# Moving the projections of batches 2 and 3 beside the routing of batches 0 and 1 in an attention and mixture-of-experts block

### What does this kernel compute?

```python
# attention: x (4, 512, 256), context (4, 512, 512) holds extra keys and values
qkv = (layernorm(x) @ w_qkv.T)                       # -> q, k, v, 16 heads of 16
k = concat([extra_k, k]); v = concat([extra_v, v])   # 1024 keys
attn = softmax((q * D ** -0.5) @ k.T)
x = x + tanh(g_xattn) * ((attn @ v) @ w_proj.T + b_proj)

# feed-forward: top 2 of 8 experts, at most 256 tokens per expert and choice
xf = layernorm(x)
scores = softmax(xf @ router_w)
expert_weights, top_experts = top_k(scores, 2)
for k in range(2):
    # the first `capacity` tokens of each expert, in order of token number
    xe = tokens_of(xf, top_experts[:, k])
    y = gelu(xe @ w1) @ w2                           # scattered back to their tokens
    out = out + y * expert_weights[:, k][:, None]
x = x + tanh(g_ffn) * (out + bias)
```

### What does the change do?

The projection of batch 2 is moved from steps 11 to 31 to steps 36 to 96, where that of batch 3 stood, and the projection of batch 3 is moved 64 steps further on. The load of a batch's first group is issued at the thirteenth step of a group instead of the second. The load of the first expert's weights moves from step 150 to 166, since its buffers overlap those of the projection. The normalising of batch 3 waits for the scatters of batch 0, which read the same tile `xd`.

```diff
@@ steps_at
-    if behind and s == 1 and g + 3 < NGROUP:
+    if behind and s == (12 if g % G == 1 else 1) and g + 3 < NGROUP:
         yield "load", g + 3
@@
 PROJECT_AT = {
-    2: {2: ["ctx_load"], 8: ["ctx_cut"], 9: ["ctx_store"], 11: ["xn"], 15: ["xn_t0"], 17: ["xn_t1"], 19: ["prj_m0"],
-        21: ["prj_m1"], 24: ["lo_q"], 25: ["prj_m2"], 27: ["prj_m3"], 28: ["lo_k", "qk_store"], 29: ["prj_v0"],
-        31: ["prj_v1"]},
-    3: {40: ["ctx_load"], 42: ["ctx_cut"], 43: ["ctx_store"], 46: ["xn"], 52: ["xn_t0"], 54: ["xn_t1"],
+    2: {2: ["ctx_load"], 8: ["ctx_cut"], 9: ["ctx_store"], 36: ["xn"], 56: ["xn_t0"], 58: ["xn_t1"],
         PERIOD + 14: ["prj_m0"], PERIOD + 16: ["prj_m1"], PERIOD + 17: ["prj_m2"], PERIOD + 19: ["prj_m3"],
-        PERIOD + 24: ["lo_q"], PERIOD + 25: ["lo_k", "qk_store"], PERIOD + 30: ["prj_v0"], PERIOD + 32: ["prj_v1"]}}
+        PERIOD + 24: ["lo_q"], PERIOD + 25: ["lo_k", "qk_store"], PERIOD + 30: ["prj_v0"], PERIOD + 32: ["prj_v1"]},
+    3: {104: ["ctx_load"], 108: ["ctx_cut"], 109: ["ctx_store"], 122: ["xn"], 2 * PERIOD + 2: ["xn_t0"],
+        2 * PERIOD + 4: ["xn_t1"], 2 * PERIOD + 14: ["prj_m0"], 2 * PERIOD + 16: ["prj_m1"],
+        2 * PERIOD + 17: ["prj_m2"], 2 * PERIOD + 19: ["prj_m3"], 2 * PERIOD + 24: ["lo_q"],
+        2 * PERIOD + 25: ["lo_k", "qk_store"], 2 * PERIOD + 30: ["prj_v0"], 2 * PERIOD + 32: ["prj_v1"]}}
-WEIGHTS_AT = 150
+WEIGHTS_AT = 166
@@ normalise(b)
                 if b == 2:
                     pool.wait_ge(xnT_ready, 4)
                 else:
-                    pool.wait_ge(misc_free, turn.at())
+                    for k in range(TOPK):
+                        pool.wait_ge(scattered[k], QT * 16)
```

### What did one profiled run look like?

How to read it: one execution, slowest core, us unless ns; L and a number is a source line. 1 busy time by engine, 2 the same in 40 slices (tenths; PEclk the granted TensorE clock), 3 DMA queues, 4 the chain that set the end, 5 groups by cost and what they waited for, 6 DMA issues and landing times.

```text
span 690.9 us, 13301 instructions
## 1 busy us (share of the span) xinstructions
PE 656.9 (95%) x5068; PEld 390.6 (57%) x5068; DVE 464.2 (67%) x700; ACT 441.9 (64%) x790; POOL 274.4 (40%) x361
## 2 busy tenths in 40 slices
PE   8989999999999999999999999997799999999993
PEld 6535334333435333443334444367698899889983
DVE  7888865989668999689997883034346445644540
ACT  2424866888667888777887787852257545754550
POOL 6162513160245360270711444322354475456533
PEclk9999999999999999999999999999999999999997
DMA  7699537487156464175533001130715454636012
GB/s 258 212 176 263 164 49 213 71 190 135 36 66 183 61 143 70 26 169 70 119 77 38 2 2 38 56 122 16 231 17 172 91 141 130 174 66 166 11 19 30
DMA packets 48765, 73.85 MB, mean 107 GB/s; under 512 B 6796, under 2 KB 31989, under 8 KB 48712
## 3 DMA queue, kind: packets, MB, share of 16 engines
q1 hardware_dynamic: 41992, 63.52, 37.8%
q0 software_dynamic: 6720, 9.61, 7.0%
HBM read 46.33 MB, written 27.36 MB: 107 GB/s over the span
## 4 chain that ended last, share of the span: by engine, by line
PE 72%; DVE 12%; POOL 7%; issue 3%; ACT 2%; DMA 2%; SPq 0%; POOLq 0%; DVEq 0%
PE ps L1419 18%; PE ps L1439 15%; PE ps L1588 13%; PE ps L1600 12%; DVE mx L1042 6%; PE ps L1327 3%; PE ps L1333 2%; PE ps L1278 2%; PE ps L1482 2%; POOL xd L717 1%; POOL xd L651 1%; ACT pexp L879 1%; PE ps L1449 1%; DVE stats L981 1%; PE ps L1473 1%
## 5 line engine op out<-in xcount | busy, mean ns | idle before, releaser
L1042 DVE TENSOR_REDUCE mx<-ps 128x1 f32<-128x1024 f32 x256 | 310.3, 1223 | 60.3 <-PE ps L1278 59.0
L879 ACT ACTIVATE pexp<-ps 128x512 f32<-128x512 f32 x512 | 278.0, 598 | 48.9 <-PE ps L1419 40.6
L1419 PE MATMUL ps<-q,k 50*128 50x512 f32 x512 | 190.8, 447 | 0.0
L1278 PE MATMUL ps<-k,q 48*128 48x512 f32 x512 | 185.0, 445 | 4.0 <-DVE mx L1042 3.5
L1439 PE MATMUL ps<-pexp,v_ones 128*32 128x256 f32 x2048 | 163.4, 391 | 4.7 <-ACT o_t L885 2.3
L1419 PEld LDWEIGHTS ps<-q,k 50*128 50x128 f32 x512 | 78.1, 184 | 94.6 <-ACT pexp L879 53.9
L1439 PEld LDWEIGHTS ps<-pexp,v_ones 128*32 128x32 f32 x2048 | 40.8, 108 | 95.6 <-issue 74.6
L945 ACT ACTIVATE hid<-ps 128x512 f32<-128x512 f32 x64 | 38.4, 600 | 87.7 <-PE ps L1588 81.2
L1278 PEld LDWEIGHTS ps<-k,q 48*128 48x128 f32 x512 | 76.2, 184 | 16.3 <-DVE mx L1042 12.0
L1600 PE MATMUL ps<-w_hi,hid_hi 128*128 128x256 f32 x256 | 72.6, 284 | 0.0
L1241 DVE TENSOR_TENSOR hid_lo<-hid,hid_hi 128x512 fp32r<-128x512 f32 x64 | 44.2, 691 | 41.7 <-ACT hid_hi L947 41.7
(11 more groups left out here) (159 smaller groups left out, 835.1 us busy)
## 6 DMA issues: line engine op xcount, KB each, us to landing
w_raw<-w SPq DMA_DIRECT2D x16, 1024.0 KB, 7.4
k<-k_parts SPq DMA_DIRECT2D x90, 128.0 KB, 4.8
q<-q_parts SPq DMA_DIRECT2D x90, 64.0 KB, 4.6
slot_rows<-empty SPq DMA_DIRECT2D x16, 259.0 KB, 5.0
xe<-slot_rows SPq DMA_DIRECT2D x7, 518.0 KB, 4.4
ctxk<-ctx_kT SPq DMA_DIRECT2D x4, 512.0 KB, 6.4
v_stash<-ctx_v SPq DMA_DIRECT2D x4, 512.0 KB, 7.7
k_parts<-ctx_hi SPq DMA_DIRECT2D x4, 512.0 KB, 3.6
```

What stands on the lines that cost most here:

```text
L879: act.activation(buf[:, 2 * pair + j, :], scores_bank(st.n), ACT.Exp).then_inc(exp_done, 1)
L1042: dve.reduce_max(mx[:, u // SLOTS_PER_GROUP % 2, at:at + 1], bank(2 * (u % 2), 2).rearrange("p a t -> p (a t)"), AX_X).then_inc(max_done, 1)
L1278: mm = pe.matmul(bank(2 * (u % 2) + at), q6[rows, col, qt * P:(qt + 1) * P], k6[rows, col, at * 512:(at + 1) * 512], start=True, stop=True)
L1419: pe.matmul(scores_bank(st.n), k6[rows, col, kt * P:(kt + 1) * P], q6[rows, col, :], start=True, stop=True).then_inc(st_ready, 1)
```

### How fast was the old version?

| what | value |
|---|---|
| time, median of 3 runs | 694.44 us (694.4 to 694.55) |
| profiled execution: its time, its span | 692.7 us, 690.9 us |
| TensorE busy (matmul) | 656.9 us, 95% |
| VectorE busy | 464.2 us, 67% |
| ScalarE busy | 441.9 us, 64% |
| GpSimd busy | 274.4 us, 40% |
| granted TensorE clock | 0.994 |
| chain that ended last, by engine | PE 72%, DVE 12%, POOL 7%, issue 3%, ACT 2%, DMA 2% |

### What was expected?

The prediction took in-order TensorE to bound the attention, so only waits count: -2.3 - 0.6 - 0.3 + 1.1 + 0.5 = -1.6 us, giving 692.8 us, range 691.0 to 695.2 us.

### What happened to the run time?

Change in run time: +0.73%.

The changed kernel takes 699.33 us (median, 698.5 to 700.56), the kernel before 694.42 us in the same comparison: ratio 1.0073, 95% interval 1.0056 to 1.0091. It is slower by 4.9 us; 692.8 us was forecast.

The account below looks back on a forecast made before the run.

Parts of the forecast that it names:

- a product costs its own time wherever it stands: Attention: TensorE, busy 19.75 of 20 us in undisturbed stretches at clock 1.00, pays projection matmuls equally anywhere; only waits count.
- 2.3 us of waits in batch 2's old place: First group, batch 2 projection: TensorE's waits of 0.9 us for GpSimd, 0.8 us for VectorE, 0.6 us at values go.
- 0.6 us of batch 3's: Batch 3's projection: the 0.6 us that its transposes waited for GpSimd go.
- the second copy of the arrangement: Batch 1's routing also gets batch 3's arrangement beside batch 0's routing: a 1.1 us values-step wait behind ScalarE's copies.
- batch 1's routing gives back 0.3 us: Batch 1's routing: perhaps 0.3 us of transposes' wait for GpSimd goes, because products now stand ahead of it.
- the load term: First group's load of batches 2 and 3: 0.5 us for both; batch 3's lands 229.9 to 231.5 us, wanted 231.8 us.
- TensorE remains the bound behind it, so the gain should last: Behind the change: TensorE still bounds the kernel, so the forecast gain of 1.6 us lasts to the end.
- the strongest way to a slower kernel: Both first-group loads land 2 us late, stores colliding with scatters and weights: 4 us against 2.1 won, 696.3 us; slower 0.17.

### Why was the prediction wrong?

**The main cause.** The change makes the kernel slower because four small transfers, the row shifts of one group, come late once. With batch 3's projection 64 steps later, its first group's load moves from the second to the thirteenth step of a group, so that it and the next group's load stand back to back (24 transfers), and the load of the first expert's weights (2 MB) moves between them and the row shifts. TensorE waits 2.96 us for the row shifts at step 176, its clock falls to half, 1.2 GHz, for 17.07 us, and that costs another 6.45 us: 9.4 us lost, against 4.3 us won until then. With the weights moved two steps, behind the row shifts, the same kernel took 690.77 us against 694.03 us of the kernel before; with the context work of batch 3 also put back to steps 40 to 43, 688.68 us against 694.35 us.

**It takes both, weights and train.** The weights at their new place in the kernel before cost nothing (694.37 against 694.03 us). The changed kernel with one of the two group loads put behind the row shifts, and the weights still ahead of them, had no wait at step 176, though it took 694.88 us because of a wait at step 128. So neither makes the row shifts of step 176 late alone; together they do. The group loads hold the row shifts too, only not for long enough: without the weights behind them the last row shift landed at 329.9 us, 0.9 us behind the last group load and 3.9 us ahead of its use.

The Trainium skill says in "DMA: Bandwidth & Descriptors", section "Queues, rings and completion order", that on each DMA engine the descriptors of one issuing engine's ring are consumed in ring order. The trace agrees: row shifts issued at the same 325.5 us landed at 329.9 us without the weights ahead of them and at 336.8 us behind them. This holds for starting, not for landing: the last piece of the weights, issued ahead of the row shifts, landed at 339.0 us, behind them.

**Step by step.** The forecast said that TensorE bounds the attention, that a product costs its own time wherever it stands, and that only waits can be won or lost. TensorE was the bound, but the rest held only in part: 6.45 us were lost to the clock while TensorE read busy, and where the products stand did matter, as this paragraph and the next show. The forecast said that 2.3 us of waits in batch 2's old place go, and 0.6 us of batch 3's. That held and was too small: by step 60 the changed kernel is 16.60 us ahead, of which about 12.7 us are moved work (six products at 1.92 us, two transposes at 0.6 us), so 3.9 us were won. The rest is not idle time in the trace: between steps 12 and 32 TensorE's busy time fell by 13.9 us, 1.2 us more than the moved work.

It said that the second copy of the arrangement costs 1.1 us and that batch 1's routing gives back 0.3 us. The 1.1 us wait came. But the routing gave back far more: in the kernel of 688.68 us, which has no late row shifts, steps 120 to 255 cost only 11.0 us more than before (its lead falls from 16.62 to 5.64 us), for the same 12.7 us of moved work. There TensorE had in part been paced by VectorE; in the chain of waits of the kernel before, the longest pieces of that stretch are row maxima:

```profile
312.48 1.17 DVE mx L1042
313.66 1.22 DVE mx L1042
...
315.92 2.35 DVE mx L1042 x2
...
319.49 2.27 DVE mx L1042 x2
```

Products placed there use time in which VectorE catches up: steps 161 to 166, which hold no product, took 9.07 us before and 7.56 us in the changed kernel. That this is where all of it came from is read from the trace and was not tried by a run. In all, 2.1 us net were forecast ahead of the load term, and 5.6 us were there with nothing late.

It put the risk on the first group's load, at 0.5 us, by a sum that was right: the step that wants that group had no wait. **This is the step that failed:** the sum stopped at the transfer that the diff names. It did not follow the queue to what is issued next, the weights, which the same diff moves, and then the row shifts, which it does not touch. What the runs showed in its place: the row shifts made TensorE wait 2.96 us and 9.4 us were lost, and with the weights alone put behind them there was no such wait and the 4.3 us won stayed. "TensorE remains the bound behind it, so the gain should last" failed with it.

The forecast also put nothing on the context work of batch 3, which the change moves from steps 40 to 43 to steps 104 to 109. There its store holds the queue until GpSimd has issued eight scatters and cut the context, and another set of row shifts comes 1.2 us late at step 128. With that work put back early this wait was gone.

It priced a late transfer at its lateness: 2 us late cost 2 us, and 696.3 us was the strongest way to a slower kernel. The cost here was 9.4 us, about three times the wait of 2.96 us, through the clock. With 20 matmuls of no use put into the wait, the same transfers 5.65 us late cost 5.65 us and the clock stayed at full; that kernel took longer in all (703.27 us), as the profiled execution had lost 4.9 us more than the changed kernel by step 172.

The Trainium skill's "TensorE: Matmul & The Clock Gate", section "HAM oscillation — how this bites in real kernels", says that a wait for a transfer can put TensorE back to its lower clock, so that the matmuls behind it start cold. The trace agrees, with 0.50 of the clock granted behind the wait and matmuls of 0.79 instead of 0.49 us.

**Left open.** In one execution 1.2 us of wait at step 128 left the clock alone and in another 1.9 us did not; what decides it was not tried. The size of the loss also varies: the 9.4 us are those of one trace, and in an execution of the kernel with the context work put back early, and the weights still ahead of the row shifts, the clock stood at half for 44.37 us behind the wait. How long the row shifts take varied too, 11.3 to 14.0 us from the first issue to the matmul that waited in three traces; why was not tried.

### What carries over to other kernels?

When a transfer is moved in a queue, follow the queue to the next small transfer that a busy engine waits for, and count all that now drains ahead of it. Put bulk loads with much slack behind small urgent ones: two steps of the weights' place were worth about 10 us. And price a new wait of TensorE with the clock behind it, not by its length alone.

### What did the runs show of the hardware?

- The granted clock fell 1.6 us into an idle stretch of 2.9 us and stayed at half for 17.07 us, although the busy row read 5.00 of 5 us behind the wait. Steps took 2.16 us instead of 1.23 us. A full busy row at a lowered clock is not full speed: the count of matmuls beside it tells (33 in 5 us instead of 52).
- The group loads filled the DMA engines (share 1.08) at 128 GB/s, the weights at 385 GB/s. So the train of group loads held the queue about three times as long per byte as the bulk load, and its issue was no sign that it had drained: the 24 were issued by 320.3 us, and the last landed at 329.3 us.
